# Two attention layers on one core: order of loads, of two maxima and of one spread in the first layer

## What was changed

On SyncE the loads of the turned blocks of a row are issued ahead of the loads of a pair of rows, and stores and loads of blocks count on one semaphore for each head instead of one for both, so each head's load waits only for its own store. The reciprocals are laid out by VectorE in the order group, head pair, half, and one transfer with a broadcast pattern spreads them instead of two. On VectorE the low part of the keys is made between the maxima of heads 2 and 3 instead of behind both.

```diff
             def spread_sums(r, par):
                 sp.wait_ge(r_stored, r * 16 + 16)
                 wait(sp, S0["og"], r)
-                for hh in range(HH0):
-                    sp.dma_start(rspread[hh * D0:(hh + 1) * D0],
-                                 sums_dram[par, 0:NH0 * JT].rearrange("(m g t) q -> g m (t q)", m=MT, g=HH0)[hh]
-                                 .partition_broadcast(D0)).then_inc(r_loaded, 16)
+                sp.dma_start(prod_sb[:, 0, 0:MT * W],
+                             sums_dram[par, 0:NH0 * JT].rearrange("(g x) q -> g (x q)", g=HH0).unsqueeze(1)
+                             .to_broadcast([HH0, D0, MT * W])).then_inc(r_loaded, 16)
...
-            def load_turned(r, par, half):
-                sp.wait_ge(b_stored[par], half * 32 + 32)
+            def load_turned(r, h, par, half):
+                sp.wait_ge(b_stored[par][h], half * 16 + 16)
                 sp.sem_inc(sp_seen, 1)
                 wait(sp, S0["av"], r - 1)
-                for h in range(2):
-                    sp.dma_start(pT_sb[:, par * NH0 + h].rearrange("p t (s c) -> p (t s) c", s=2),
-                                 turned_dram[par, h].rearrange("s (p u) c -> p s (u c)", u=JT)
-                                 ).then_inc(b_loaded[par], 16)
+                sp.dma_start(pT_sb[:, par * NH0 + h].rearrange("p t (s c) -> p (t s) c", s=2),
+                             turned_dram[par, h].rearrange("s (p u) c -> p s (u c)", u=JT)
+                             ).then_inc(b_loaded[par][h], 16)
 
             def row0(b, k, prv, cur, nxt):
                 r = b * 4 + k
+                if cur:
+                    load_turned(r, 0, k % 2, b * 2 + k // 2)
+                    load_turned(r, 1, k % 2, b * 2 + k // 2)
                 if cur and k % 2 == 0 and not (isinstance(b, int) and b * 2 + k // 2 + 2 >= NP):
                     load_pair(b * 2 + k // 2 + 2, k // 2)
                 if cur:
-                    load_turned(r, k % 2, b * 2 + k // 2)
                     store_sums(r, k % 2)
...
             def invert_sums0(r, par):
...
-                v.reciprocal(rpad[:, 0:NH0 * JT], rsum[:, par, 0:NH0 * JT]).then_inc(S0["den"], 1)
+                v.reciprocal(rpad[:, 0:NH0 * JT].rearrange("p (g m t) -> p m g t", g=HH0, t=JT),
+                             rsum[:, par, 0:NH0 * JT].rearrange("p (m g t) -> p m g t", g=HH0, t=JT)
+                             ).then_inc(S0["den"], 1)
...
                 if cur:
-                    for h in range(2, NH0):
-                        bias_and_max(S0, r, h, NH0, k % 2, nbias0, psS0[h])
+                    bias_and_max(S0, r, 2, NH0, k % 2, nbias0, psS0[2])
                 if nxt:
                     low_part(qk_sb[:, par, 3], qk_sb[:, par, 2], psJ0[1], 1.0, S0["kh"], S0["ke"], r + 2)
+                if cur:
+                    bias_and_max(S0, r, 3, NH0, k % 2, nbias0, psS0[3])
+                if nxt:
                     low_part(qk_sb[:, par, 1], qk_sb[:, par, 0], psJ0[0], -SCALE0, S0["qh"], S0["qe"], r + 2)
```

More of the change, by code:

```diff
@@ L219, in two_layers @@
         r_stored, r_loaded = sem("r_stored"), sem("r_loaded")
-        b_stored = [sem("b_stored0"), sem("b_stored1")]
-        b_loaded = [sem("b_loaded0"), sem("b_loaded1")]
+        b_stored = [[sem(f"b_stored{par}_{h}") for h in range(2)] for par in range(2)]
+        b_loaded = [[sem(f"b_loaded{par}_{h}") for h in range(2)] for par in range(2)]
         c_loaded = [sem("c_loaded0"), sem("c_loaded1")]
@@ L322, in store_sums @@
                 sp.wait_ge(S0["turned"], r + 1)
-                wait(sp, r_loaded, r * (16 * HH0) - 16 * HH0)
+                wait(sp, r_loaded, r * 16 - 16)
                 sp.dma_start(sums_dram[par].rearrange("c (s j) -> s c j", j=SQ), rturned[:]).then_inc(r_stored, 16)
@@ L336, in store_blocks @@
                 sp.sem_inc(sp_seen, 1)
-                wait(sp, b_loaded[par], half * 32)
+                wait(sp, b_loaded[par][h], half * 16)
                 sp.dma_start(turned_dram[par, h].rearrange("s (j x) c -> (s j) (x c)", j=32),
-                             blocks[:, h].rearrange("p x t j -> p (x t j)")).then_inc(b_stored[par], 16)
-            def load_turned(r, par, half):
-                sp.wait_ge(b_stored[par], half * 32 + 32)
+                             blocks[:, h].rearrange("p x t j -> p (x t j)")).then_inc(b_stored[par][h], 16)
+            def load_turned(r, h, par, half):
+                sp.wait_ge(b_stored[par][h], half * 16 + 16)
                 sp.sem_inc(sp_seen, 1)
                 wait(sp, S0["av"], r - 1)
-                for h in range(2):
-                    sp.dma_start(pT_sb[:, par * NH0 + h].rearrange("p t (s c) -> p (t s) c", s=2),
-                                 turned_dram[par, h].rearrange("s (p u) c -> p s (u c)", u=JT)
-                                 ).then_inc(b_loaded[par], 16)
+                sp.dma_start(pT_sb[:, par * NH0 + h].rearrange("p t (s c) -> p (t s) c", s=2),
+                             turned_dram[par, h].rearrange("s (p u) c -> p s (u c)", u=JT)
+                             ).then_inc(b_loaded[par][h], 16)
             def row0(b, k, prv, cur, nxt):
                 r = b * 4 + k
+                if cur:
+                    load_turned(r, 0, k % 2, b * 2 + k // 2)
+                    load_turned(r, 1, k % 2, b * 2 + k // 2)
                 if cur and k % 2 == 0 and not (isinstance(b, int) and b * 2 + k // 2 + 2 >= NP):
@@ L471, in normalise_outputs @@
                 pool.wait_ge(S0["gate"], r + 1)
-                pool.wait_ge(r_loaded, r * (16 * HH0) + 16 * HH0)
+                pool.wait_ge(r_loaded, r * 16 + 16)
                 wait(pool, S0["out"], r)
@@ L635, in weigh_values0 @@
                 pe.wait_ge(S0["pt"], r * 2 + 2)
-                pe.wait_ge(b_loaded[par], half * 32 + 32)
+                for h in range(2):
+                    pe.wait_ge(b_loaded[par][h], half * 16 + 16)
                 pe.wait_ge(S0["ve"], r + 1)
@@ L1061, in turn_blocks @@
                 if half is not None:
-                    dve.wait_ge(b_stored[before], half * 32 + 32)
+                    dve.wait_ge(b_stored[before][h], half * 16 + 16)
                 for t in range(JT):
```

## What the kernel has to compute

```python
# layer 0: x is (1, 128 channels, 256, 256), 4 heads of 64, attention along the last axis of every row i
y = group_norm(x);  z = layer_norm(y) * ln_w + ln_b
q, k, v, g = (einsum('oc,bcij->boij', w, z) for w in (wq, wk, wv, wg))
bias = einsum('hc,bcij->bhij', wb, z)
a = softmax(einsum('bhcij,bhcik->bhijk', q, k) / sqrt(64) + bias[:, :, None])
x = x + wrep @ (sigmoid(g + wg_b) * einsum('bhijk,bhcik->bhcij', a, v)) + wrep_b
# layer 1: the same kind of attention, 8 heads of 32, over 128 rows of 256 positions
x = x + layer_1(group_norm(x))
```

## Baseline

| what | value |
|---|---|
| median of 3 runs | 4605.89 us (4602.83 to 4611.76) |
| profiled execution, own time / span | 4598.44 / 4596.7 us |
| busy over the span: PE, DVE, ACT, POOL | 92%, 86%, 79%, 54% |
| 600 to 2400 us (first layer): PE, DVE, ACT, POOL busy | 1680.08, 1585.00, 1473.20, 1366.93 us of 1800 |
| 300 to 2640 us (first layer): PE, DVE busy | 2139.13, 2037.68 us of 2340 |
| first layer, median from issue to landing: block store, block load, one spread of sums | 2.0, 3.8, 3.0 us |
| SyncE's issues around 1214 us: two spreads, three loads of a pair, two block loads | 1.25, 0.42 + 0.38 + 0.38, 0.93 us |

### Profiler output for the unedited kernel

How to read it: one execution, slowest core, us unless ns; L and a number is a source line. 1 busy time by engine, 2 the same in 40 slices (tenths; PEclk the granted TensorE clock), 3 DMA queues, 4 the chain that set the end, 5 groups by cost and what they waited for, 6 DMA issues and landing times.

```text
span 4596.7 us, 139180 instructions
## 1 busy us (share of the span) xinstructions
PE 4216.2 (92%) x39172; PEld 3119.9 (68%) x39172; DVE 3931.3 (86%) x12527; ACT 3611.9 (79%) x11400; POOL 2478.0 (54%) x2207
## 2 busy tenths in 40 slices
PE   4547999999999999999999979999999999999999
PEld 0105666666666666666666668888888888888887
DVE  7767888888888888888888868888888888888888
ACT  3436888888888888888888858888888888888887
POOL 3005777777777777777777633333333333333333
PEclk8778999999999999999999989999999999999999
DMA  9985666666666666666666634444444444444443
GB/s 334 333 302 167 205 211 207 210 207 209 205 210 209 206 213 208 211 205 209 206 211 208 200 86 106 108 104 106 106 107 104 106 107 104 106 106 108 103 106 93
DMA packets 780179, 787.33 MB, mean 171 GB/s; under 512 B 108273, under 2 KB 607345, under 8 KB 780145
## 3 DMA queue, kind: packets, MB, share of 16 engines
q1 hardware_dynamic: 780144, 786.93, 55.5%
HBM read 443.75 MB, written 208.67 MB: 142 GB/s over the span
## 4 chain that ended last, share of the span: by engine, by line
PE 52%; DVE 15%; issue 10%; DMA 10%; SPq 7%; ACT 3%; POOL 2%; DVEq 1%; ACTq 0%; POOLq 0%
PE ps L756 11%; PE ps L658 10%; DMA pT_sb<-turned_dram 6%; DVE prod L1064 6%; PE ps L674 5%; PE ps L619 5%; DVE ps L1046 4%; PE ps L804 4%; PE ps L792 4%; PE ps L648 3%; PE ps L714 3%; PE ps L608 3%; ACT p_sb L855 2%; DVE nmax L1046 2%; DVE qk_sb L1106 2%
## 5 line engine op out<-in xcount | busy, mean ns | idle before, releaser
L1046 DVE CUSTOM_DVE_ANT_0 ps<-ps,nbias 128x256 f32<-128x256 f32 x4096 | 1628.3, 450 | 403.0 <-PE ps L619 218.4
L844 ACT ACTIVATE p_sb<-ps,nmax 128x256 f32<-128x256 f32 x2048 | 960.5, 480 | 245.9 <-DVE nmax L1046 237.9
L855 ACT ACTIVATE p_sb<-ps,nmax 128x256 f32<-128x256 f32 x2048 | 941.7, 472 | 106.1 <-DVE nmax L1046 106.1
L1064 DVE STREAM_TRANSPOSE prod<-p_sb 128x256 f32<-128x256 f32 x1024 | 604.1, 629 | 18.0 <-ACT p_sb L855 1.1
L658 PE MATMUL ps<-ident_sb,p_sb 128*128 128x128 f32 x4096 | 615.0, 273 | 0.0
L474 POOL TENSOR_TENSOR og_sb<-gr_sb,prod 128x512 f32<-128x512 f32 x256 | 325.6, 1272 | 512.2 <-DMA prod<-sums_dram 491.2
L1046 DVE DVE_READ_ACCUMULATOR2_ANT nmax<- 128x1 f32 x4096 | 581.7, 142 | 0.0
L648 PE MATMUL ps<-pT_sb,v_sb 128*64 128x256 f32 x4096 | 499.7, 386 | 54.3 <-DMA pT_sb<-turned_dram 50.7
L1106 DVE SCALAR_TENSOR_TENSOR qk_sb<-ps,qk_sb 128x512 f16<-128x512 f32 x768 | 506.8, 689 | 15.2 <-ACT qk_sb L887 9.8
L524 POOL TENSOR_TENSOR ya<-ya,mean_r 128x512 f32<-128x512 f32 x128 | 164.0, 1281 | 647.2 <-DMA ya<-x_dram 641.5
L658 PEld LDWEIGHTS ps<-ident_sb,p_sb 128*128 128x128 f32 x4096 | 479.8, 141 | 12.3 <-ACT p_sb L844 0.4
(11 more groups left out here) (144 smaller groups left out, 9276.8 us busy)
## 6 DMA issues: line engine op xcount, KB each, us to landing
turned_dram<-prod SPq DMA_DIRECT2D x512, 256.0 KB, 2.0
pT_sb<-turned_dram SPq DMA_DIRECT2D x512, 256.0 KB, 3.8
stacked<-qk_sb SPq DMA_DIRECT2D x2048, 64.0 KB, 2.0
prod<-sums_dram SPq DMA_DIRECT2D x512, 128.0 KB, 3.0
x_in<-in_x_dram SPq DMA_DIRECT2D x128, 256.0 KB, 3.0
w_in<-in_ln_w_dram SPq DMA_DIRECT2D x128, 256.0 KB, 3.2
b_in<-in_ln_b_dram SPq DMA_DIRECT2D x128, 256.0 KB, 4.1
x_dram<-x SPq DMA_DIRECT2D x128, 256.0 KB, 2.1
```

The costliest lines, as they stand in the source:

```text
L844: nc.scalar.activation(p_sb[:, h % 4, t, :], psS[h % 2][:, t, :], ACT.Exp, bias=nmax[:, par, 2 * h + t:2 * h + t + 1], scale=-1.0, accum_o ...
L855: nc.scalar.activation(p_sb[:, h, t, :], psS0[h][:, t, :], ACT.Exp, bias=nmax[:, par, 2 * h + t:2 * h + t + 1], scale=-1.0, accum_out=rsum ...
L1046: last = v.tensor_tensor_reduce(bank[:, t, :], bank[:, t, :], nbias[:, h, t, :], 1.0, BIG, ALU.add, ALU.min, nmax[:, par, 2 * h + t:2 * h ...
L1064: last = v.transpose(blocks[:, h, :, t, :].rearrange("p (i u) j -> p i u j", u=JT), p_sb[:, h, t, :].rearrange("p (u j i) -> p i u j", u=J ...
```

## Expected

It took a first-layer row to be bounded by VectorE's own chain. Savings of 10 and 19.2 us made 29 us in 1800, 38 us in the layer's 2340; three quarters, 28 us, gave 4578 us, range 4545 to 4606 us.

## On the chip

The changed kernel takes 5808.01 us (median of 4 runs, 5795.76 to 5810.24) against 4605.83 us before (median of 4 runs): a ratio of 1.26, with a 95% interval of 1.2577 to 1.2622. The profiled execution has a span of 5808.0 us. The added time lies in the first layer. Its stage ends at about slice 27 of 40 of the longer span, and TensorE, VectorE and ScalarE are all less busy in it.

What follows compares the result with a forecast made beforehand.

Steps and rivals of the forecast that it cites:

- brings GpSimd's product forward: First layer: the single spread makes GpSimd's product earlier, and with it the output product VectorE waits for, 19.2 us.
- a later maximum of head 3: First layer: it delays ScalarE until VectorE's turning of blocks waits 0.2 us in 256 rows: 4626 us; slower had chance 0.12.
- the row is bounded by VectorE's chain to the scores alone: First layer: VectorE works without a gap up to the low queries, then waits for scores, 143.9 us in 203 rows.
- the hold on the weighing of values: First layer, row after a pair's loads: a late block load holds the weighing; should go in nearly all 68 rows.
- 28 us: Whole kernel: the saving counted, three quarters of 38 us in the first layer, giving 4578 us.
- The move of the low keys: First layer: should give little, since the scores also need the low queries, which end at 1233.36 in either order.
- its two terms: First layer: 10 of 143.9 us of VectorE's waits for scores go, and 19.2 us for the output product may go.
- a floor of 0.66 us a row: First layer: VectorE's wait for the scores stays at 0.66 us a row, so 134 of 143.9 us stay.
- its wait for the output product: First layer: VectorE's wait at L1138, 19.2 us, may go too through the single spread.

## Afterwards

### Why the prediction was wrong

The main cause is the single spreading transfer. Its source pattern has 2 outermost, and it ran on two of the 16 DMA engines: 2 completion posts a row instead of 32, and two streams of packets that took 6 us. GpSimd's product, which waits for it, started 8.27 us after the issue on average instead of 3.89 us. Put alone on the kernel before, the single transfer took 5811.13 us; with two transfers of 16 engines put back in the changed kernel, it took 4575.48 us. The Trainium skill, in *DMA: Bandwidth & Descriptors*, section "Rules for kernel authors", says that a small outermost size confines a DMA to at most that many engines, and names a leading zero-stride broadcast as the example. The trace agrees, with 2 posts a row for the one spread with 2 outermost, and 8 a row in a run with two spreads of 4 outermost each.

**The step that failed: that the single spread "brings GpSimd's product forward".** The prediction counted the issue that is saved (two took 1.25 us on SyncE, one takes 0.57) and put the change of the transfer's own duration at nothing, without a reason. The saved issue was worth 0.68 us, and even so the product came 4.38 us later. Nothing in the sum held the number of engines that carry a transfer, and the way to a slower kernel that it named was another, a later maximum of head 3.

**A second step let the loss through in full: that the row is bounded by VectorE's chain to the scores alone.** There was a second ring of nearly the same length. It runs from a spread's issue to the product, and then back by the output product, the residual, head 1's turned block and its store to the next spread. Before, the two halves took 3.89 and 4.99 us on average. The shortest way back of 202 rows was 4.63 us, so the spread had about 0.4 us to spare. In the changed kernel they take 8.27 and 5.31 us. A row grew from 8.87 to 13.5 us; the 4.67 us more are 1195 us over 256 rows, where the two times differ by 1202 us. With two spreads on four engines each (4 outermost in each source) the halves took 6.55 and 4.92 us and the kernel 5260.63 us: what the spread takes longer is added to the row.

A small part of the loss comes from TensorE. In the stretch from 600 to 2400 us its granted clock was 0.88 against 1.00. The four output matmuls of a row, 1.03 us before, took 2.00 us behind an idle time of 4.28 us, about the lower of the two levels, 1.2 GHz, and 1.13 us in a row where the idle time was 2.02 us:

```profile
1230.73 2.00 PE L734 MATMUL ps<-og_sb,wrep_sb 128*128 128x256 f32 x4 [4.28 <-POOL og_sb L474]
```

TensorE's busy time rose from 4216.2 to 4613.9 us for the same 39,172 matmuls. Little of these 398 us lies on the ring: the way back took 5.59 us on average in the 74 rows where the four matmuls took over 1.9 us, and 4.88 us in the 44 where they took under 1.2. The slower clock thus makes 0.4 us or so of a row (5.31 less 4.88), an estimate from these rows; the 4.38 us that the product came later stand ahead of these matmuls.

**What held.** The loads ahead of the pair's were to remove the hold on the weighing of values, and the sum counted 28 us for all that the change would save. With two spreads put back that hold was gone, and the kernel took 0.9922 of the time before (0.9906 to 0.9939), which is 36 us of 4611.64, the median of its runs beside it. With two spreads and the low keys back behind both maxima it took 0.9956 (0.9941 to 0.9970), about 20 us less. The move of the low keys was to give little: alone it gave 0.9988 (0.9977 to 0.9998), about 6 us. The feared loss by head 3's later maximum, which was to make 4626 us, did not come; the kernel became slower by another way.

That the gain with two spreads is near the 28 us is in part luck, since its two terms came out otherwise (600 to 2400 us):

```profile
DVE ps L1048 <- PE ps L609: 119.5, 206, 0.6
...
DVE x L1144 <- PE ps L735: 41.0, 65, 1.1
```

VectorE's wait for the scores was to stop at a floor of 0.66 us a row and fell to 0.58; its wait for the output product was to go, and rose from 19.2 to 41.0 us. With the low keys back behind both maxima the wait for the scores was 134.6 us in 205 rows, which is the floor.

### What to carry to other kernels

When transfers are merged, look at the outermost size of both patterns before counting the issue that is saved. A spread whose source begins with 2 can be slower as one transfer on two engines than as two on sixteen, here 8.27 us from issue to use against 3.8 to 3.9. The number of engines can be read in a profile from the count of small packets per transfer. And before a transfer is called harmless, follow its landing round to its own next issue: a ring without slack takes every added microsecond once a row.

### What the runs showed of the hardware

- Two transfers on two engines each did not run side by side on four. With two spreads whose sources have 2 outermost each, the product came 9.52 us after the issue on average and a row took 15.0 us; with 4 outermost, 6.55 us and 11.5 us. In the row issued at 1207.55 us the trace has two streams of 2 KB packets from 1208.93 to 1212.19 us, as with the single spread, and not four. This fits both transfers using the same two engines; which engines they were the traces here don't say. The same page of the Trainium skill, in "Why a DMA increments its semaphore by 16 and not by 1", states that such a transfer from SyncE's queue uses the lowest-numbered engines, which would make them the same two.
- With a transfer on two engines, full-width ones issued behind it land later: in the changed kernel the median from issue to landing of the block loads rose from 3.8 to 8.0 us, and of the pair's three loads from 3.0, 3.2 and 4.1 to 4.9, 5.4 and 7.2 us (with the single spread alone and the loads in their old order, to 6.0 us and to 3.5, 4.2 and 8.5 us), while the mean busy share of the 16 engines in 600 to 2400 us fell from 0.65 to 0.43 with the change. In the changed kernel those loads were off the path: TensorE's waits for the block loads did not show.
